# The value's time mix of a recurrence layer: half of it moved from VectorE into two folded weight sets

### What does this kernel compute?

```python
xx = jnp.pad(x, ((0, 0), (1, 0), (0, 0)))[:, :-1]
xk = x * time_mix_k + xx * (1.0 - time_mix_k)
xv = x * time_mix_v + xx * (1.0 - time_mix_v)
xr = x * time_mix_r + xx * (1.0 - time_mix_r)
k = jnp.einsum('btc,dc->btd', xk, Wk)
v = jnp.einsum('btc,dc->btd', xv, Wv)
sr = jax.nn.sigmoid(jnp.einsum('btc,dc->btd', xr, Wr))
w = -jnp.exp(time_decay)
rwkv = sr * _wkv(w, time_first, k, v)
return jnp.einsum('btd,cd->btc', rwkv, Wo)
```

### What does the change do?

The upper four chunks of `WvT` (input channels 512 to 1023) are now read in float32 through the staging buffers, and ScalarE multiplies each by `tmv` and by `1 - tmv` into two bf16 sets. VectorE mixes the value for the lower half only (`[:2 - h]`: key and value for h = 0, key alone for h = 1). A value group has 4 matmuls on the mixed input and 8 on the normed one for each 128 outputs, 12 in place of 8. To make room, `xv` has half its size, and the mean's square, the variance and the second norm's factor share one buffer, for which ScalarE has one more wait.

```diff
-    wv = A.alloc("p1_wv", 128, EC * D, BF16)
+    wv = A.alloc("p1_wv", 128, 4 * D, BF16)
+    wv1 = A.alloc("p1_wv_now", 128, 4 * D, BF16)
+    wv2 = A.alloc("p1_wv_before", 128, 4 * D, BF16)
 ...
-    xv = [A.alloc(f"p1_xv{i}", 128, EC * TT, BF16) for i in range(2)]
+    xv = [A.alloc(f"p1_xv{i}", 128, HW, BF16) for i in range(2)]
 ...
-    var = A.alloc("p1_var", 128, TT, F32)
     rs1 = A.alloc("p1_rstd1", 128, TT, F32)
-    rs2 = A.alloc("p1_rstd2", 128, TT, F32)
+    var = msq
+    rs2 = msq
 ...
         def x_in(t):
             s, t0 = place(t)
             if t >= 2:
-                e.wait_ge(xvs, 2 * (t - 1))
+                e.wait_ge(xks, 2 * (t - 1))
 ...
-        for k in range(2 * EC):
-            if k >= 4:
-                if k - 4 < EC:
-                    e.wait_ge(wrf, k - 3)
-                else:
-                    e.wait_ge(woc, k - 4 - EC + 1)
-            src = dr["WrT"] if k < EC else dr["WoT"]
-            c = k % EC
+        for k in range(4 + 2 * EC):
+            if 4 <= k < 8:
+                e.wait_ge(wvf, k - 3)
+            elif 8 <= k < 8 + EC:
+                e.wait_ge(wrf, k - 7)
+            elif k >= 8 + EC:
+                e.wait_ge(woc, k - 7 - EC)
+            src = dr["WvT"] if k < 4 else dr["WrT"] if k < 4 + EC else dr["WoT"]
+            c = k + 4 if k < 4 else (k - 4) % EC
             e.dma_start(out=wst[k % 4][:, :],
                         in_=src.ap()[128 * c:128 * (c + 1), :]).then_inc(d_ws[k % 4], 16)
 ...
-        for t, h, done in ((wk, "WkT", d_wk), (wv, "WvT", d_wv)):
-            e.dma_start(out=ap3(t, 0, [[EC * D, 128], [D, EC], [1, D]]),
-                        in_=dr[h].ap().rearrange("(c p) d -> p c d", p=128)).then_inc(done, 16)
+        e.dma_start(out=ap3(wk, 0, [[EC * D, 128], [D, EC], [1, D]]),
+                    in_=dr["WkT"].ap().rearrange("(c p) d -> p c d", p=128)).then_inc(d_wk, 16)
+        e.dma_start(out=ap3(wv, 0, [[4 * D, 128], [D, 4], [1, D]]),
+                    in_=dr["WvT"].ap().rearrange("(c p) d -> p c d", p=128)
+                    [:, 0:4, :]).then_inc(d_wv, 16)
 ...
-            for dst, tm, name, done in ((xk, tmk, "k", xks), (xv, tmv, "v", xvs)):
+            for dst, tm, name, done in ((xk, tmk, "k", xks), (xv, tmv, "v", xvs))[:2 - h]:
                 if t >= 2:
                     e.wait_ge(pg, GROUP[(name, t - 2, 1)] + 1)
                 for c in range(4 * h, 4 * h + 4):
 ...
+        def fold_wv(c):
+            e.wait_ge(d_ws[c % 4], 16)
+            e.activation(out=wv1[:, c * D:(c + 1) * D], in_=wst[c % 4][:, :], func=AF.Copy,
+                         scale=tmv[:, c + 4:c + 5])
+            e.activation(out=wv2[:, c * D:(c + 1) * D], in_=wst[c % 4][:, :], func=AF.Copy,
+                         scale=omv[:, c + 4:c + 5]).then_inc(wvf, 1)
+
         def fold_wr(c):
-            e.wait_ge(d_ws[c % 4], 16 * (c // 4 + 1))
+            e.wait_ge(d_ws[c % 4], 16 * (c // 4 + 2))
             e.activation(out=wr1[:, c * D:(c + 1) * D], in_=wst[c % 4][:, :], func=AF.Copy,
                          scale=tmr[:, c:c + 1])
             e.activation(out=wr2[:, c * D:(c + 1) * D], in_=wst[c % 4][:, :], func=AF.Copy,
                          scale=omr[:, c:c + 1]).then_inc(wrf, 1)
 ...
             e.wait_ge(st1, t + 1)
             if t >= 1:
                 e.wait_ge(vs, t)
+            if t >= 4:
+                e.wait_ge(oss, 2 * (t - 3))
             e.drain()
             e.activation(out=msq[:, :], in_=mean[t % 2], func=AF.Square).then_inc(ms, 1)
 ...
                 if j == -2:
+                    for c in range(4):
+                        fold_wv(c)
                     for c in range(EC):
 ...
-                for ec in range(EC):
-                    for k, (w, src, row, off) in enumerate(ops):
-                        ins = e.matmul(out[:, m * TT:(m + 1) * TT],
-                                       w[:, ec * D + dc * 128: ec * D + dc * 128 + 128],
-                                       src[:, ec * row + off: ec * row + off + TT],
-                                       start=(ec == 0 and k == 0),
-                                       stop=(ec == EC - 1 and k == len(ops) - 1))
+                last = len(ops) - 1
+                for k, (w, wc, src, at) in enumerate(ops):
+                    ins = e.matmul(out[:, m * TT:(m + 1) * TT],
+                                   w[:, wc * D + dc * 128: wc * D + dc * 128 + 128],
+                                   src[:, at:at + TT], start=(k == 0), stop=(k == last))
             ins.then_inc(pg, 1)
 
         def k_group(t, h):
             if t == 0 and h == 0:
                 e.wait_ge(d_wk, 16)
             e.wait_ge(xks, 2 * t + 2)
-            group(("k", t, h), ((wk, xk[t % 2], TT, 0),))
+            group(("k", t, h), [(wk, c, xk[t % 2], c * TT) for c in range(EC)])
 
         def v_group(t, h):
             if t == 0 and h == 0:
                 e.wait_ge(d_wv, 16)
-            e.wait_ge(xvs, 2 * t + 2)
-            group(("v", t, h), ((wv, xv[t % 2], TT, 0),))
+                e.wait_ge(wvf, 4)
+            s, t0 = place(t)
+            e.wait_ge(xvs, t + 1)
+            group(("v", t, h), [(wv, c, xv[t % 2], c * TT) for c in range(4)]
+                  + [(w, c - 4, xln[s], c * CW + o) for c in range(4, EC)
+                     for w, o in ((wv1, 1), (wv2, 0))])
 
         def r_group(t, h):
             s, t0 = place(t)
             if t == 0 and h == 0:
                 e.wait_ge(wrf, EC)
-            group(("r", t, h), ((wr1, xln[s], CW, 1), (wr2, xln[s], CW, 0)))
+            group(("r", t, h), [(w, c, xln[s], c * CW + o) for c in range(EC)
+                               for w, o in ((wr1, 1), (wr2, 0))])
 
         def o_group(t, h):
             e.wait_ge(rws, 2 * t + 2)
             if t == 0 and h == 0:
                 e.wait_ge(woc, EC)
-            group(("o", t, h), ((wo, rw[t % 2], TT, 0),))
+            group(("o", t, h), [(wo, c, rw[t % 2], c * TT) for c in range(EC)])
```

More of the change, by code:

```diff
@@ L101, in phase1 @@
     omr = A.alloc("p1_one_minus_tmr", 128, EC, F32)
+    omv = A.alloc("p1_one_minus_tmv", 128, EC, F32)
     wdec = A.alloc("p1_wdec", 128, EC, F32)
@@ L159, in phase1 @@
     wrf = sem("p1_wr_folded")
+    wvf = sem("p1_wv_folded")
     woc = sem("p1_wo_centered")
@@ L257, in sync @@
         for b in range(4):
-            e.wait_ge(d_ws[b], 64)
+            e.wait_ge(d_ws[b], 80)
         for b in range(2):
@@ L307, in vector @@
                         op0=ALU.mult, op1=ALU.add)
+        e.tensor_scalar(out=omv[:, :], in0=tmv[:, :], scalar1=-1.0, scalar2=1.0,
+                        op0=ALU.mult, op1=ALU.add)
         e.wait_ge(wexp, 1)
@@ L317, in center_wo @@
         def center_wo(c):
-            k = EC + c
+            k = 4 + EC + c
             e.wait_ge(wos, c + 1)
```

### What did one profiled run look like?

One profiled execution on the slowest core, in us unless ns is written; L12 is line 12 of the kernel. 1 busy time (PEld: TensorE's weight loads), 2 busy tenths in 40 slices (PEclk: granted clock), 3 DMA queues, 4 the chain that ended last, 5 costly groups with the idle time before them and its releaser, 6 DMA issues. The chain is left out here.

```text
span 3960.9 us, 49071 instructions; the slowest of 8 cores (3938.9 to 3960.9 us)
## 1 busy us (share of the span) xinstructions
PE 3079.4 (78%) x16452; PEld 1591.1 (40%) x16452; DVE 2223.0 (56%) x2677; ACT 1831.7 (46%) x2443; POOL 312.1 (8%) x661
## 2 busy tenths in 40 slices
PE   2777777782769999999994899918788855778784
PEld 1666666671334444444442344403233322333331
DVE  2899999983964535453543555534443425544435
ACT  3677777773213333333330222207576843557670
POOL 0000000000000000000000011113111013211100
PEclk7888888996879999999997999956788977888897
DMA  9466555524631001101102633251112131111211
GB/s 208 92 116 117 108 113 101 108 63 106 212 107 43 11 33 43 43 7 37 43 22 74 144 117 119 81 178 56 65 31 69 31 121 48 36 67 33 67 40 45
DMA packets 160449, 312.56 MB, mean 79 GB/s; under 512 B 9168, under 2 KB 85232, under 8 KB 160208
## 3 DMA queue, kind: packets, MB, share of 16 engines
q0 software_dynamic: 60896, 124.20, 13.9%
q1 hardware_dynamic: 90096, 151.66, 12.9%
q10 hardware_dynamic: 9216, 33.56, 2.9%
HBM read 248.31 MB, written 96.73 MB: 87 GB/s over the span
## 5 line engine op out<-in xcount | busy, mean ns | idle before, releaser
L1897 ACT ACTIVATE p_pt<-pd 128x1024 bf16<-128x1024 f32 (+1 forms) x640 | 549.6, 894 | 415.9 <-PE pd L1956 411.8
L1137 PE MATMUL pd<-p_xln,p_wfq 128*128 128x512 bf16 x2048 | 462.6, 380 | 20.9 <-DVE p_wfq L890 20.9
L1975 PE MATMUL pd<-p_pt,p_vse 128*128 128x512 bf16 (+3 forms) x1280 | 378.6, 383 | 128.9 <-POOL p_pt L1729 122.4
L1158 PE MATMUL pd<-p_hb,p_wpq 128*128 128x512 bf16 x2048 | 452.5, 382 | 28.0 <-DVE p_wpq L890 20.1
L1956 PE MATMUL pd<-p_q,p_k 65*128 65x512 bf16 (+3 forms) x1280 | 382.4, 385 | 117.5 <-ACT p_pt L1897 81.9
L1158 PEld LDWEIGHTS pd<-p_hb,p_wpq 128*128 128x128 fp8e4 x2048 | 201.0, 98 | 276.6 <-issue 40.7
L1050 ACT ACTIVATE p_hb<-pd 128x512 bf16<-128x512 f32 x256 | 150.2, 597 | 345.5 <-PE pd L1137 345.2
L1137 PEld LDWEIGHTS pd<-p_xln,p_wfq 128*128 128x128 fp8e4 x2048 | 200.9, 98 | 264.5 <-issue 24.4
L643 PE MATMUL pd<-p_xk,p_wk 128*128 128x256 bf16 x1024 | 146.3, 312 | 187.7 <-DVE p_xk L353 175.6
L1786 DVE TENSOR_TENSOR p_ot<-pd,p_rc 64x512 bf16<-64x512 f32 x128 | 88.1, 688 | 293.9 <-ACT p_rc L1907 293.3
L1956 PEld LDWEIGHTS pd<-p_q,p_k 65*128 65x128 bf16 x1280 | 115.5, 104 | 328.1 <-issue 266.5
(11 more groups left out here) (262 smaller groups left out, 5150.4 us busy)
## 6 DMA issues: line engine op xcount, KB each, us to landing
p_xin<-x SPq DMA_DIRECT2D x16, 2048.0 KB, 9.0
p_xin<-x SPq DMA_DIRECT2D x16, 1024.0 KB
p_w_abs<-WfcT ACTq DMA_DIRECT2D x32, 512.0 KB, 4.8
x<-x SPq DMA_DIRECT2D x16, 1024.0 KB, 15.1
x<-p_o_scaled POOLq DMA_DIRECT2D x32, 512.0 KB, 8.0
p_w_abs<-WprT ACTq DMA_DIRECT2D x32, 512.0 KB, 4.2
p_wst<-WfcT SPq DMA_DIRECT2D x8, 2048.0 KB, 8.6
p_wst<-WprT SPq DMA_DIRECT2D x8, 2048.0 KB, 7.9
```

The costliest lines, as they stand in the source:

```text
L1137: ins = e.matmul(ring[c % 4][:, :], wfq[:, ec * HFF + c * 128: ec * HFF + c * 128 + 128], xln[:, ec * TT:(ec + 1) * TT], start=(ec == 0), ...
L1158: ins = e.matmul(ring[dc % 4][:, :], wpq[:, hc * D + dc * 128: hc * D + dc * 128 + 128], hb[:, hc * TT:(hc + 1) * TT], start=(hc == 0), st ...
L1897: e.activation(out=ptb[G % 4][:, 0:w], in_=sc[G % 2][:, 0:w], func=AF.Exp).then_inc(pex, 1)
L1975: ins = e.matmul(ob[h % 2][:, q0:q0 + w], vse[:, km * VW + off: km * VW + off + 128], ptb[G % 4][:, c0:c0 + w], start=(g == 0 and c0 == 0) ...
```

### What were the times without the change?

| | |
|---|---|
| times of three runs | 3973.12, 4093.59, 4303.18 us |
| the profiled execution's own time | 3962.51 us |
| its span, slowest core | 3960.9 us |
| spans of the 8 cores | 3938.9 to 3960.9 us |
| busy, whole span | PE 78%, DVE 56%, ACT 46%, POOL 8% |
| busy from 200 to 860 us | DVE 618.72 us, PE 500.26 us, ACT 483.92 us |
| granted clock in that stretch | 0.88 |

### What was predicted before the run?

Once per tile, a path from xk through k matmuls, sums, v matmuls, copy of v and reciprocal sets the pace. First v group 26 us plus start 8 us: 34 on 3973 makes 4007; predicted 4005 us, range 3975 to 4045.

### What happened to the run time?

The edit cost 0.68% of the run time.

The changed kernel takes 3998.7 us in the median of 6 runs, 3995.88 to 4000.06 in its four undisturbed runs; the kernel before took 3963.83, 3973.12 and 3974.34 us in its undisturbed runs. The ratio is 1.0068, 95% interval 1.0049 to 1.0088: 27 us slower, 19 to 35. The two profiled executions took 3962.51 and 3995.88 us.

The account below looks back on a forecast made before the run.

Parts of the forecast that it names:

- The removed block turns into waiting: VectorE, recurrence stage: the upper half's value mix lies beside the path; its 1.67 us per tile becomes idle time.
- The longer first group costs 1.74 us per tile: TensorE, first v group: 32 to 48 matmuls on the path add 1.74 us per tile, 26 us over 15 tiles.
- The second group falls into idle time: TensorE, second v group: its added 1.74 us per tile fits in 12.57 us of idle time before the next k group.
- the k group, put at nothing: TensorE's k matmuls after xk: placed on the path, with no term for any growth in their time.
- a way to the other side: TensorE keeps its clock in the k matmuls: 1.4 us per tile back, 3965 us if ScalarE also catches up; no separate chance.
- The start: ScalarE ahead of the first tile: 8 more folds of 1.04 us each, costing 8 us.
- The sum: Whole kernel: 34 us slower, from 3973 us to 4007 us; predicted 4005 us.
- the lower half's mix: VectorE's value block that stays: claimed to lie on the path, unlike the removed upper half's block; no separate size.

### Why was the prediction right in its direction and off in two terms?

The main cause of the loss: the 16 matmuls that the change adds to the first value group of each tile lie on the path that sets the tile's period, and the work that it takes from VectorE doesn't. With the first group alone cut back to 32 matmuls, which leaves out part of v, the kernel took 3953 to 3964 us; with the second alone cut back it took 3994 to 4001 us, the same as the changed kernel's 3996 to 4000 us. With the longer first group, more of the key's matmuls ran at the lower clock too, on the same path.

- **The removed block turns into waiting: right.** VectorE's mix of 1.67 us per tile was said to lie beside the path. With it put back as unused work the kernel took 3998 and 4002 us, and the wait before the multiply that needs the reciprocal fell from 5.5 to 3.9 us. That an engine is busy 94% of a stage (618.72 of 660 us) does not say that each of its blocks is on the path: 1.4 us of waiting for ScalarE, once per tile, was enough to show one that was not.
- **The longer first group costs 1.74 us per tile: right.** The leg from the mean's square to the copy of v grew from 3.49 to 5.21 us, by 1.72; times 15 tiles, 26 us, as forecast.
- **The second group falls into idle time: right.** Cutting it back gave nothing, and TensorE only waited longer for xk, 12.3 us.
- **The step that failed: the k group, put at nothing.** The prediction has the k matmuls on its path and gives their growth no term. It let the clock appear only as a way to the other side, a fuller TensorE that might keep its clock and give 1.4 us per tile back. The leg from xk to the copy of k grew instead, from 5.96 to 6.78 us, since more of the k matmuls ran at a granted clock of 0.50: in one tile of each the mean clock of the group was 0.72 over 5.03 us before and 0.56 over 6.36 us after. That is another 0.8 us x 14 tiles = 11 us on the shown cores (9 us by the mean of 8 cores, 5.99 to 6.66). Together with the v group that makes the 2.5 us by which the period of a tile grew, 51.9 to 54.4 us. It lies on the path: with TensorE filled with unused matmuls in the changed kernel the clock of the stage was 1.00, the leg 3.96 us and the time 3965 to 3974 us, level with the kernel before (ratio 1.0005, 0.9987 to 1.0023). That is not the clock alone: the kernel before with such filling took 3949.4 us in its one undisturbed run, and had a period of 50.6 us against 51.7. The Trainium skill, TensorE: Matmul & The Clock Gate, section "HAM oscillation — how this bites in real kernels", describes this pattern: when TensorE waits between bursts of matmuls, its clock falls and each burst begins at the lower rate. The trace agrees: 0.50 in the first 1.9 us of the k group, 1.00 in the v group behind it.
- **The start: mis-sized.** 8 us were forecast for 8 folds. They take 8.3 us, but the first chunk of weights came 5.3 us earlier (43.39 against 48.73 us); that half of the value's matrix is gone from the other queue may be why, which was not tried. The first write of the numerator came 3.5 us later in the mean of the cores (122.7 against 119.2), and the longer first value group ahead of it is in that; with that group cut back and the same start it came at 119.2 us.
- **The sum.** 34 us were forecast, which makes 4007 us where the text says 4005; 27 were measured by the times, 19 to 35 by the interval, and 3998.7 us lies within 3975 to 4045. That it came so near is in part luck: the start was put too high by 4.5 us or more, and the k group too low by 9 to 11. With both set right the sum is 38.5 to 40.5 us, and in the traces the stage's last numerator is 39.5 us later, the mean of the cores' spans 37 us longer. The three undisturbed times of the kernel before were also on the high side: beside the experiments it took 3959 to 3981 us in 13 runs that count as undisturbed, median 3966, which is some 32 us below the changed kernel. The forecast was laid on 3973 us, the lowest of the three times, and does not say why that one; read against their median of 4093.59 us, 4005 us would look like a gain, though the text forecasts a loss.

Left open: why the leg from xk to the copy of k stayed between about 6.4 and 7.0 us in every tile of the changed kernel from the fifth on, on all 8 cores, while before it went round between 5.3 and 7.4. The idle time's length doesn't explain it: with 12.3 us of waiting (second group cut back) the leg was 6.62 us, with about 10.5 us (first group cut back) 6.08 us. In the runs without filling the long leg goes with the period of 54.4 us and the varying one with 52; what ties it to the period was not tried. Nor was it tried whether the lower half's mix, which stays, is on the path, as the prediction says.

### What carries over to other kernels?

Before work is moved from the busiest engine to an idler one, find for each block whether it lies between what the busiest engine hands over and a wait of that engine for what comes back. Here a block in front of such a wait was worth nothing, and work added to the engine that was waited for cost its full length, though that engine had 12 us of idle time in each tile. One wait of 1.4 us per tile, in an engine 94% busy, decided the sign. When a waited-for burst of matmuls follows idle time, price it at the lower clock, and look at how it changes from tile to tile.

### What did the runs show of the hardware?

- Matmuls on weights that nobody needs, put in TensorE's idle time, raised the granted clock of the stage from 0.88 to 1.00 and cut 32 matmuls of 256 columns from 6.4 to 3.65 us. TensorE was then busy 97% of the stretch (643.42 of 660 us), and the clock did not fall for it there: the changed kernel gained about 30 us, the kernel before some 17 (3949.4 us once, against about 3966).
- The share of a burst at the lower clock is not given by the idle time ahead of it: about 12.3 us of it went with a leg from xk to the copy of k of 6.6 us in one kernel and about 6.0 in another.
- A float32 output of 256 elements in place of bf16 made no difference to VectorE's mix: 1.67 us for four either way.
